# Score tiles of 32 queries by 4 heads, turned by VectorE block transposes

### What does this kernel compute?

```python
# b = 32, n = 273, dim = 128, heads = 8, d = 16
q, k, v = jnp.split(x @ w_qkv.T + b_qkv, 3, axis=-1)      # to heads: (b, 8, 273, 16)
q, k = rope2d(q), rope2d(k)
logits = jnp.einsum('bhid,bhjd->bhij', q, k) * scale
logits = jnp.einsum('bhij,gh->bgij', logits, w_pre)
attn = jax.nn.softmax(logits, axis=-1)
attn = jnp.einsum('bhij,gh->bgij', attn, w_post)
out = jnp.einsum('bhij,bhjd->bhid', attn, v)
...
h = h + out.transpose(0, 2, 1, 3).reshape(b, n, dim) @ w_out.T + b_out
h = h + ffn(layernorm(h))        # 8 experts, two for each token
```

### What does the change do?

A slot's two score tiles become two blocks of 32 queries, each with 4 mixed heads in its 128 rows (9 blocks by 2 groups of heads, 18 tiles, 9 slots). The tile of probabilities, padded to 288 keys, is then turned by one VectorE transpose of 32x32 blocks (128x576 elements for a slot): rows become (head, key of a block of 32), columns the queries, and nothing goes through TensorE, PSUM or a copy. The weighted product sums over 4 heads by 32 keys, so the values are projected into 9 blocks, each repeated for 4 heads. Both tiles are scaled on ScalarE. The special way of the last 17 queries and keys is gone. The rotation of queries and keys takes one projection each instead of two: the products with the sines are moved to the other half of the partitions by DMA before GpSimd adds them. The embedding is done two samples ahead, the routing a step later, and in each slot TensorE's weighted products stand before the scores. The product for the experts' shifted bias moves from behind the steps into the first sample. What lies behind the attention steps is otherwise unchanged. Cut to its core:

```diff
+KB = 32
+NB = -(-N // KB)
+NPAD = NB * KB
+HR = 128 // KB
+NG = NH // HR
+NU = NG * NB // 2
...
+EB = 3
...
+            def swap(j, n):
+                sp.wait_ge(S["sin_k" if n else "sin_q"], j + 1)
+                for h in range(2):
+                    to, of = slice(h * D // 2, (h + 1) * D // 2), slice((1 - h) * D // 2, (2 - h) * D // 2)
+                    sp.dma_start(swapped[to, n, :], rsn[of, n, :]).then_inc(S["swap_k" if n else "swap_q"], 16)
...
+            def rope_add_q(b):
+                pool.wait_ge(S["rope_q"], b + 1)
+                pool.wait_ge(S["swap_q"], 32 * b + 32)
...
+                g_.tensor_tensor(qT[:], rc[:, 0, :], swapped[:, 0, :], ALU.add).then_inc(S["q_sb"], 1)
...
+                nc.scalar.activation(qs[:, g // HR, :, g % HR, :], qT[:].rearrange("p (b n) -> p b n", b=NB), ACT.Copy, scale=wpre[:, g:g + 1]
...
+                    act.wait_ge(S["probsT"], NU * i + u - EB + 1)
...
             def scaled(i, u):
...
+                for t in range(2):
+                    rows = E[:, u % EB, t, 0:N]
+                    last = nc.scalar.activation(rows, rows, ACT.Copy, scale=rsum[:, u, t:t + 1])
+                last.then_inc(S["probs"], 1)
...
-            def probsT(i, u):
...
-            def restT(i, r):
...
+                nc.scalar.copy(xnT[:], PS[:, MA, 0:NPAD].rearrange("p (b n) -> p b n", b=NB).unsqueeze(2).broadcast_to(
+                    [D, NB, HR, KB])).then_inc(S["xnT_sb"], 1)
...
             def rope_mul(b, n):
...
+                v.scalar_tensor_tensor(rsn[:, n, :], PS[:, bank, 0:NPAD], bqk[:, n:n + 1], cosT[:, 1, :],
+                                       ALU.add, ALU.mult).then_inc(sin, 1)
+                v.scalar_tensor_tensor(rc[:, n, :], PS[:, bank, 0:NPAD], bqk[:, n:n + 1], cosT[:, 0, :],
+                                       ALU.add, ALU.mult).then_inc(cos, 1)
...
+            def values(b, par, r):
+                dve.wait_ge(S["v_ps"], 3 * b + r + 1)
                 if not below(b, 2):
+                    dve.wait_ge(S["av_ps"], NU * (b - 2) + (6, 8, 9)[r])
+                v.tensor_tensor(VP[:, par, :, 3 * r:3 * r + 3],
+                                PS[:, MC, 0:3 * D].rearrange("p (b d) -> p b d", b=3).unsqueeze(1).broadcast_to(
+                                    [128, NG, 3, D]),
+                                wpost.unsqueeze(2).broadcast_to([128, NG, 3, D]), ALU.mult).then_inc(S["vp"], 1)
...
-            def head_probs(i, u):
...
-            def own_keys(i, par):
...
+            def turn(i, par, u):
+                dve.wait_ge(S["probs"], NU * i + u + 1)
                 if not below(i, 2):
+                    dve.wait_ge(S["av_ps"], NU * (i - 1))
+                if 2 * u + 1 == NB:
+                    to = TA[:, par, :, :, NPAD - KB:NPAD]
+                else:
+                    g, t = (0, 2 * u) if 2 * u < NB else (1, 2 * u - NB - 1)
+                    to = TA[:, par, g, :, t * KB:(t + 2) * KB].rearrange("p b (t n) -> p t b n", t=2)
+                v.transpose(to, E[:, u % EB]).then_inc(S["probsT"], 1)
...
+            def queries(b):
+                pe.wait_ge(S["xnT_sb"], b + 1)
+                if below(b, 1):
+                    pe.wait_ge(S["qkv_weights"], 32)
+                mm(PS[:, MA, 0:NPAD], wqkv[:, 0:D], xnT[:, :, 0, :], start=True, stop=True).then_inc(S["q_ps"], 1)
+            def keys(b):
+                if not below(b, 1):
+                    pe.wait_ge(S["vp"], 3 * b)
+                mm(PS[:, MC, 0:NPAD], wqkv[:, D:2 * D], xnT[:, :, 0, :], start=True, stop=True).then_inc(S["k_ps"], 1)
+            def vproj(b, r):
+                if r == 0:
+                    pe.wait_ge(S["rope_k"], b + 1)
+                else:
+                    pe.wait_ge(S["vp"], 3 * b + r)
+                for n in range(3):
+                    last = mm(PS[:, MC, n * D:(n + 1) * D], xnT[:, 3 * r + n].rearrange("p a n -> p (a n)"),
+                              wqkv[:, 2 * D:3 * D], start=True, stop=True)
                 last.then_inc(S["v_ps"], 1)
...
             def scores(i, par, u):
                 if u == 0:
+                    pe.wait_ge(S["k_sb"], i + 1)
+                    pe.wait_ge(S["q_scaled"], NH * i + HR)
+                if u == NU // 2:
+                    pe.wait_ge(S["q_scaled"], NH * i + NH)
                 if not (below(i, 1) and u < 2):
                     pe.wait_ge(S["exp"], 2 * (NU * i + u - 1))
                 for t in range(2):
+                    g, block = divmod(2 * u + t, NB)
+                    if 2 * u + 1 == NB:
+                        g, block = t, NB - 1
+                    elif g == 1:
+                        block -= 1
+                    last = mm(PS[:, 2 * ((par + u) % 2) + t, 0:N],
+                              qs[:, g, block].rearrange("p a n -> p (a n)"), kT[:, par, 0:N],
+                              start=True, stop=True)
+                last.then_inc(S["scores_ps"], 1)
...
-            def probs_T(i, u):
...
-            def rest_T(i, par, r):
...
+            def weighted(i, par, n):
...
+                for m in (2 * n, 2 * n + 1):
+                    if m == NB:
+                        pe.wait_ge(S["probsT"], NU * i + NU)
+                    last = mm(PS[:, ACC, 0:N], VP[:, par, m // NB, m % NB, :], TA[:, par, m // NB, m % NB, 0:N],
+                              start=(m == 0), stop=(m == 2 * NB - 1))
...
+            def step(i, par):
                 for u in range(NU):
+                    if u >= 7 and here(i):
+                        weighted(i, par, u - 7)
+                    if u < 7 and here(i - 1):
+                        weighted(i - 1, 1 - par, u + 2)
+                    if here(i):
                         scores(i, par, u)
+                    if u in (1, 2, 3, 4) and below(i, 1) and i == 0:
+                        shifted_bias(u - 1)
+                    if u == 1 and here(i):
+                        vproj(i, 2)
+                    if u == 1 and here(i + 1):
+                        xn_T(i + 1)
+                    if u == 1 and here(i - 2):
+                        proj(i - 2)
+                    if u == 2 and here(i + 1):
+                        queries(i + 1)
+                    if u == 3 and here(i - 3):
+                        rank(i - 3)
+                    if u == 4 and here(i + 1):
+                        keys(i + 1)
+                    if u in (4, 5, 6) and here(i + 2):
+                        tok(i + 2, par, u - 4)
+                    if u == 6 and here(i + 1):
+                        vproj(i + 1, 0)
+                    if u == 6 and here(i - 2):
+                        x2T_(i - 2, par)
+                    if u == 8 and here(i + 1):
+                        vproj(i + 1, 1)
+                    if u == 8 and here(i - 2):
                         gate(i - 2)
+            steps(step)(pe)
```

More of the change, by code:

```diff
@@ L55 @@
 DUMMY = NE * REGION
-EB = 4
 UP = 4
@@ L62 @@
 SMALL = {
-    "b_qkr": (D, (4,)),
+    "b_qk": (D, (2,)),
     "b_v": (D, (1,)),
@@ L139, in early_fusion_kernel @@
         xn = sb("xn", [R, NT, D])
[L140 to L151, removed]
+        xnT = sb("xnT", [D, NB, HR, KB])
+        rc = sb("rc", [D, 2, NPAD])
+        rsn = sb("rsn", [D, 2, NPAD])
+        swapped = sb("swapped", [D, 2, NPAD])
+        qT = sb("qT", [D, NPAD])
+        kT = sb("kT", [D, 2, NPAD])
+        qs = sb("qs", [D, NG, NB, HR, KB])
+        VP = sb("VP", [128, 2, NG, NB, D])
         nmax = sb("nmax", [128, NU, 2])
@@ L256, in below, with here, done_before, steps @@
             return isinstance(b, int) and b < n
[L258 to L295, removed]
+        def here(i):
+            return not isinstance(i, int) or 0 <= i < B
+        def done_before(i, u, lag):
+            return (i, u - lag) if u >= lag else (i - 1, u - lag + NU)
+        def steps(step):
+            def run(eng):
+                for i in range(-2, 6):
+                    step(i, i % 2)
+                with eng.Fori(6, B - 5, 2) as i:
+                    step(i, 0)
+                    step(i + 1, 1)
+                for i in range(B - 4, B + 3):
+                    step(i, i % 2)
+            return run
         def slots(eng, total, stages, by_expert=(), ring=UP):
@@ L348, in load, with load_txt @@
                 sp.dma_start(xt[:, p], x[b]).then_inc(S[f"x{p}"], 16)
-            def load_txt(b):
-                if below(b, 1):
+            def load_txt(b, par):
+                if below(b, 2):
                     sp.wait_ge(S["setup_gpsimd"], 1)
                 else:
-                    sp.wait_ge(S["xn"], b)
-                    sp.wait_ge(S["hb"], b)
-                sp.dma_start(H0[0:TXT, 2, :], txt[b]).then_inc(S["txt_loaded"], 16)
+                    sp.wait_ge(S["xn"], b - 1)
+                    sp.wait_ge(S["hb"], b - 1)
+                sp.dma_start(H0[0:TXT, par, 2, :], txt[b]).then_inc(S["txt_loaded"], 16)
             load(0, 0)
-            load_txt(0)
-            sp.dma_start(wqkv[:], w_qkvr).then_inc(S["qkv_weights"], 16)
```

(225 more changed lines are left out.)

390 lines of the change are left out of this document (91 added, 299 removed).

### Where does the old version spend its time?

The page is one execution under the profiler, slowest core; times in us unless marked ns, Lnnn a source line. Parts: engine busy times, 40 slices in busy tenths (PEclk is TensorE's granted clock), DMA queues, the critical chain, the costliest instruction groups (busy, mean ns, idle before and its releaser), DMA issues.

```text
span 1418.4 us, 34325 instructions
## 1 busy us (share of the span) xinstructions
PE 1295.6 (91%) x8234; PEld 1078.6 (76%) x8235; DVE 904.4 (64%) x3163; ACT 1026.0 (72%) x3008; POOL 852.1 (60%) x1873
## 2 busy tenths in 40 slices
PE   5899999999999999999999999999589999997774
PEld 4677787777788777788777778777589999996321
DVE  3766666776666776666776666775356666664665
ACT  2788887888887888887888887888145555553776
POOL 1126666556666556665556665566846666665676
PEclk9999999999999999999999999999689999998998
DMA  6001111111111011111111111100222222221664
GB/s 255 19 28 32 34 53 37 31 35 31 33 52 36 31 35 31 37 48 36 31 35 31 38 47 36 31 19 14 67 74 80 79 79 82 78 79 56 190 183 112
DMA packets 69187, 82.89 MB, mean 58 GB/s; under 512 B 11204, under 2 KB 59327, under 8 KB 68626
## 3 DMA queue, kind: packets, MB, share of 16 engines
q1 hardware_dynamic: 57264, 57.17, 13.7%
q0 software_dynamic: 11008, 19.06, 4.2%
q10 hardware_dynamic: 866, 6.12, 1.1%
HBM read 52.64 MB, written 30.64 MB: 59 GB/s over the span
## 4 chain that ended last, share of the span: by engine, by line
PE 54%; DVE 18%; POOL 9%; issue 9%; ACT 6%; DMA 1%; DVEq 1%; POOLq 0%; ACTq 0%; SPq 0%
PE PS L1263 10%; PE PS L1415 9%; PE PS L1225 8%; PE PS L1179 6%; PE PS L1243 4%; DVE bst L856 4%; DVE nmax L934 3%; PE PS L1402 3%; PE PS L1403 3%; PE PS L1404 3%; ACT E L686 2%; PE PS L1269 2%; POOL rs L452 2%; DVE xn L881 2%; POOL qT L475 2%
## 5 line engine op out<-in xcount | busy, mean ns | idle before, releaser
L1225 PE MATMUL PS<-kT,qs 128*128 128x273 f32 x1024 | 280.9, 397 | 1.8 <-ACT E L686 1.4
L1263 PE MATMUL PS<-AT,VP 128*128 128x273 f32 x1024 | 278.5, 394 | 0.0
L686 ACT ACTIVATE E<-PS,nmax 128x273 f32<-128x273 f32 x512 | 243.9, 484 | 25.8 <-DVE nmax L934 21.3
L934 DVE TENSOR_REDUCE nmax<-PS 128x2 f32<-128x546 f32 (+1 forms) x288 | 206.8, 718 | 72.2 <-PE PS L1225 72.2
L571 POOL DMA_INDIRECT dram_routed<-xr,slu x192 | 188.9, 984 | 60.6 <-issue 60.6
L1225 PEld LDWEIGHTS PS<-kT,qs 128*128 128x128 f32 x1024 | 184.2, 190 | 35.7 <-issue 2.9
L627 POOL DMA_INDIRECT dram_results<-arena,du x152 | 156.4, 1029 | 64.8 <-issue 64.2
L713 ACT COPY AT<-PS 128x512 f32<-128x512 f32 x256 | 150.2, 587 | 59.0 <-PE PS L1243 59.0
L1263 PEld LDWEIGHTS PS<-AT,VP 128*128 128x128 f32 x1024 | 175.3, 191 | 20.2
L1243 PEld LDWEIGHTS PS<-small,E 128*128 128x128 f32 x1024 | 125.9, 141 | 52.8 <-ACT ATR L720 22.2
L1243 PE MATMUL PS<-small,E 128*128 128x128 f32 x1024 | 156.2, 274 | 8.9 <-ACT ATR L720 8.7
(11 more groups left out here) (181 smaller groups left out, 2741.0 us busy)
## 6 DMA issues: line engine op xcount, KB each, us to landing
arena<-in_x SPq DMA_DIRECT2D x32, 588.0 KB, 3.7
arena<-dram_routed SPq DMA_DIRECT2D x76, 144.0 KB, 2.4
dram_h<-H SPq DMA_DIRECT2D x32, 147.0 KB
w1hl<-dram_h SPq DMA_DIRECT2D x32, 147.0 KB
stage<-dram_results SPq DMA_DIRECT2D x16, 196.0 KB
AT<-dram_results SPq DMA_DIRECT2D x16, 196.0 KB
out<-VP SPq DMA_DIRECT2D x32, 98.0 KB
dram_routed<-xr,slu POOLq DMA_INDIRECT x192, 2.3
```

What stands on the lines that cost most here:

```text
L686: nc.scalar.activation(bank, PS[0:rows, 2 * ((par + u) % 2) + t, 0:N], ACT.Exp, bias=nmax[0:rows, u, t:t + 1], accum_out=esum[0:rows, u, t ...
L934: v.tensor_reduce(nmax[0:rows, u], PS[0:rows, b0:b0 + 2, 0:N], AX.X, ALU.max, negate=True).then_inc(S["max"], 1)
L1225: last = mm(PS[0:rows, 2 * ((par + u) % 2) + t, 0:N], q, kT[:, par, 0:N], start=True, stop=True)
L1263: last = mm(acc, VP[:, par, g, c, :], AT[:, g, c, :], start=(g == 0 and c == 0), stop=False)
```

### How long did it take before?

| | before |
|---|---|
| time, median of 3 runs | 1421.75 us (1420.57 to 1422.17) |
| the profiled execution, its own time / its span | 1420.51 / 1418.4 us |
| TensorE matmul busy | 1295.6 us (91%), 8234 instructions |
| VectorE busy | 904.4 us (64%) |
| ScalarE busy | 1026.0 us (72%) |
| GpSimd busy | 852.1 us (60%) |
| mean granted TensorE clock | 0.977 |

### What happened to the run time?

The edit cost 11.4% of the run time.

The changed kernel takes 1585.13 us (median of 4 runs, 1577.13 to 1586.80) against 1421.96 us: 1.1137 times as long, 95% interval 1.1097 to 1.1177. The forecast was 1320 us, faster.

The account below looks back on a forecast made before the run. TensorE, setting the pace, falls from 29.28 to about 25.4 us, ScalarE and VectorE near 24; with waits 27.2 us a step, 3.2 saved, 102 over 32 steps, ends cancelling: 1320 us, 8 in 10 within 1285 to 1375, faster 0.90.

Parts of the forecast that it names:

- the allowance for waits: Attention steps: three engines at 24 to 25.4 us, tied slot by slot, will not run without waits; 27.2 us a step expected.
- The work: Busy time per attention step after the change: TensorE about 25.4 us, ScalarE near 24, VectorE about 24, GpSimd lighter.
- The strongest way to the other side: Strided float32 transpose takes two passes, about 1.5 us; VectorE holds 31 us a step, kernel near 1445 us; slower 0.08.
- VectorE's sum: VectorE per step: 20.5 - 3.5 (eight scalings of 0.39 us) + 6.8 (nine transposes at 0.75), about 24 us.
- The ends: Outside the steps: deeper pipeline adds a few microseconds, the passage to the experts shrinks a little; taken to cancel.
- The passage from the last scores to the first second-layer product of the experts: After the attention steps: the bias product leaves this passage, which shrinks a little.

### Why was the prediction wrong?

**The main cause.** The changed kernel takes 1585.13 us because ScalarE's instructions stand in places where TensorE, in three slots of nine, has to wait for them with nothing in hand (6.2 us a sample), and because TensorE's clock falls behind about half of these waits (28 of 60). It is not the block transposes, the work or the DMA moves. With the last query scalings one slot earlier, all of them ahead of the slot's exponentials, and the scores ahead of the weighted products, and all else of the change kept, the kernel takes 1317.57 us: 0.926 of the kernel before, 268 us below the changed kernel.

**The step that failed** is the allowance for waits. The forecast took three engines with 24 to 25.4 us of work a sample and allowed 1.8 us of waits, 27.2 us a step. The changed kernel takes 34.9: 7.1 us of it are waits, and the work itself takes 27.8, partly at a lower clock, for which the forecast had no term. It was an allowance by feeling, made from sums of busy time; the waits themselves stood in the code and were not followed. Before, the scores of slot u needed one scaled query head, which ScalarE made three slots ahead, and in 25 samples of its trace they never waited for one. After the change a tile holds four heads, so slots 0 and 4 each need a whole group of four, and ScalarE makes the fourth behind the exponentials of the slot just before (8 and 3). Those exponentials read the previous slot's scores, so the two score buffers no longer overlap there: 2 us of idle TensorE twice a sample (79.9 us in 20 samples). In slot 7 the first weighted product needs the accumulator that ScalarE is still to copy out, and because weighted products precede the scores, the scores wait too: 2.2 us a sample (44.0 us in 20).

**The size of each.** Scaling the queries early, with all else as in the change, gave 1430.57 us, 155 us less than the changed kernel; that edit moved the last scaling of each group by a slot and all scalings ahead of the exponentials, and the two were not told apart. The scores ahead of the weighted products alone gave 1509.06 us, 76 us less. Together they gave 268, which is 37 more than the sum. Scaling early with that order in slot 7 alone gave 1352.46 us: of the 113 us that the order still costs once the queries are early, 78 are slot 7's. Of the other 35, a wait for the sample's last transpose in slot 2 is the one that the trace shows; at 0.6 us a sample it would be about 20 us, which no run shows by itself, and the rest stays open.

**Waits and clock.** From the first scores to the last a sample takes 34.9 us in the changed kernel and 26.7 with both edits. TensorE's busy share of the steps (636.66 of 800 us, and 613.99 of 660) makes of this 27.8 us busy and 7.1 idle against 24.9 and 1.9. So of the 8.2 us a sample about 5.2 are idle time, and for 2.9 the same work keeps TensorE busy longer. Most of the 2.9 is the lower clock: a mean granted clock of 0.93 against 1.00 is about 2.4 us in 34.9, an estimate from these two numbers; what the rest is was not looked for. Where the clock is low it doubles the time: at 0.50, in 2.2 us behind one of slot 4's waits, four score instructions took 2.18 us against 1.08. No run changed the clock without the waits.

**What was right.** The work was priced well. With both edits TensorE is busy 24.9 us a sample (forecast 25.4), ScalarE 590.53 of 660 us or 23.9 (forecast 24), VectorE 574.26 of 660 or 23.2 (forecast 24); a sample takes 26.7 us (forecast 27.2), the kernel 1317.57 us (forecast 1320). The forecast time is that of the same change with most of its waits out of the way. That the two times lie within 3 us is in part luck: the 1.8 us of waits came from no row and met 1.9; and in the profiled execution, the longest of six at 1325.42 us, the steps save 104.8 us (forecast 102) but the ends cost 9.9 (forecast none).

**The strongest way to the other side** was named wrongly: a transpose in two passes, 1.5 us. The transpose took 769 ns for 576 elements, 1.34 ns each, beside 723 ns for a reduction over 546, 1.32 ns each: one pass, as priced. The Trainium skill, "Vector Engine (DVE) Microarchitecture Reference", section 3.8, has the 32x32 transpose at one element per cycle and lane; the trace agrees in so far as the transpose takes no longer for an element than the reduction does. In VectorE's sum 3.5 us was taken off for eight scalings of 0.39 us, which are 3.1; the total stays near 24.

**DMA moves.** The exchange of the halves by DMA had no term in the forecast, and needed none: with GpSimd no longer waiting for it, which leaves the exchange out of the rotation, the kernel took 1582.90 us in one run.

**The ends** were taken to cancel. What lies outside the stretch from the first to the last scores grew from 457.8 us (1418.4 less 960.6) to 468.2 us (1584.8 less 1116.6), about 10 us. The passage from the last scores to the first second-layer product of the experts, which the forecast had shrink a little, grew from 53.5 us (986.3 to 1039.8) to 60.8 (1145.1 to 1205.9); the first scores come 2.8 us later (28.5 against 25.7). The term was small, but it was put at nothing without a row.

### What carries over to other kernels?

When a tile comes to hold several heads, its first matmul needs all their inputs: look up for each wait which instruction of the other engine raises the count last, and what that instruction stands behind in its own queue. Sums of busy time do not show what a producer placed one slot late costs: here moving ScalarE's scalings forward by up to a slot was worth 155 us with the same work on every engine. So follow the first user of each buffer through all queues before summing busy times. An instruction that may have to wait for another engine goes behind those that can run now: the scores before the weighted products were worth 76 us here, and 113 with the queries scaled early.

### What did the runs show of the hardware?

TensorE's clock fell behind some waits of about 2 us and not behind others of the same length. In the changed kernel, 300 to 1000 us, the granted clock was below 1.00 behind 28 of 60 waits of 1.57 to 2.31 us. One idle time of 1.98 us (until 607.5) was followed by 0.50 for 2.2 us and four score instructions in 2.18 us, another of 1.98 us (until 331.4) by the same four in 1.18 us. With the queries scaled early it fell behind 11 of 18 waits of 2.0 to 2.2 us for the attention output, and with both edits behind none of the 20 for the same output, which were 1.06 to 1.25 us long; there the mean granted clock was 1.00 over 660 us. Single score instructions took up to 823 ns where the median is 393. The Trainium skill, "Trainium Architecture — The Big Picture", section "What this means for kernel authors", states that TensorE runs at 1.2 or 2.4 GHz depending on recent activity; the trace agrees, with granted clocks of 0.50 and 1.00. Where the score products ran at the lower level, VectorE and ScalarE were waiting for them: in the 3.3 us from 620.1 us, at a granted clock of 0.62, both did nothing.
